# First attention of a fused two-layer block: order of the first statistics, place of the root, number of warming products, place of the sums over w1

### What is the reference?

```python
def _L0_xattn_ref(q, k, v, q_norm_w, k_norm_w, w_out):
    q = _rms_norm(q, q_norm_w)             # over all 256 columns
    k = _rms_norm(k, k_norm_w)             # over all 64 columns
    ...                                     # 16 query heads, 4 key heads, 16 wide
    q = q * cos + _rotate_half(q) * sin
    k = k * cos + _rotate_half(k) * sin
    scores = jnp.einsum('bgnqd,bgkd->bgnqk', qg, k) * scale
    scores = jnp.where(causal, scores, -1e+30)
    attn = softmax(scores)
    out = jnp.einsum('bgnqk,bgkd->bgnqd', attn, v)
    return out @ w_out.T

def _weight_quant(w):                       # w1 (1024 x 256), and w2 likewise
    scale = 1.0 / jnp.clip(jnp.mean(jnp.abs(w)), EPS, None)
    return jnp.clip(jnp.round(w * scale), -1.0, 1.0) / scale
def _bitlinear(x, w, b):
    return einsum(_act_quant(x), _weight_quant(w)) + b
...
x = x + tanh(g_xattn[0]) * _L0_xattn_ref(_layernorm(x), ctx, ctx, q_norm_w, k_norm_w, w_out)
x = x + tanh(g_ffn[0]) * _L0_ffn_ref(_layernorm(x), w1, b1, w2, b2)   # bitlinear, gelu, bitlinear
x = x + tanh(g_xattn[1]) * _L1_xattn_ref(_layernorm(x), ctx, ...)     # 16 latent heads
x = x + tanh(g_ffn[1]) * _L1_ffn_ref(_layernorm(x), ...)              # 64 experts, top 8
```

### Which lines change?

- The parameters are fetched ahead of ctx, and the identity tile of the transposes now comes by ScalarE's queue instead of SyncE's; the causal mask has a semaphore of its own.
- VectorE and ScalarE take the variance and root of x (queries) ahead of those of ctx (keys). The queries' normalisation multiplies by the weight first, without the root; the root is multiplied in during the rotation (scalar_tensor_tensor). GpSimd multiplies the keys by their weight ahead of the root, and VectorE takes over the last addition of the keys' rotation.
- TensorE turns the queries of sets 0 and 1, then the keys, then the queries of sets 2 and 3.
- 19 warming products at the start instead of 24.
- ScalarE's two sums over w1 stand behind the exponentials of the last set instead of behind those of sets 1 and 2; their product with ones and their scale follow the last set; the table load of the square root and the fold's copy stand ahead of the signs of w1; the 3 warming products stand between the two output products.

```diff
@@ -77,7 +77,8 @@
 CONSTS = (("cos0", HD), ("sin0", HD), ("cos0k", KT * HD), ("sin0k", KT * HD), ("ident", P), ("causal", T),
           ("cosk", KT * DC), ("sink", KT * DC), ("cosq", FCH * P), ("sinq", FCH * P))
 CONSTS_ROPE = 2 * HD + 2 * KT * HD
-CONSTS_EARLY = CONSTS_ROPE + P + T
+CONSTS_TURN = CONSTS_ROPE + P
+CONSTS_EARLY = CONSTS_TURN + T
 
 
 def offsets(table):
@@ -166,7 +167,7 @@
 FOLD_BANK = (7, 7, 7, 3, 4, 7, 5, 3, 4, 7, 6, 3, 1, 0, 6, 3)
 FOLD_BY_DVE = (7, 8, 9, 10, 13, 15)
 
-WARM = {"start": 24, "scores": 4, "attn": 3, "norm": 1, "gelu": 4, "y": 1, "router": 10}
+WARM = {"start": 19, "scores": 4, "attn": 3, "norm": 1, "gelu": 4, "y": 1, "router": 10}
 
 
 def folds_before(point):
@@ -418,7 +419,7 @@
         def _(sp):
             sp.dma_start(x_sb[:], x).then_inc(x_in, 16)
             sp.dma_start(c_sb[:, 0:CONSTS_ROPE], consts[:, 0:CONSTS_ROPE]).then_inc(rope_in, 16)
-            sp.dma_start(c_sb[:, CONSTS_ROPE:CONSTS_EARLY], consts[:, CONSTS_ROPE:CONSTS_EARLY]).then_inc(c_in, 16)
+            sp.dma_start(c_sb[:, CONSTS_TURN:CONSTS_EARLY], consts[:, CONSTS_TURN:CONSTS_EARLY]).then_inc(causal_in, 16)
             sp.dma_start(w_raw[:, 0], w1).then_inc(w1_in, 16)
             sp.dma_start(w_raw[:, 1], w2).then_inc(w2_in, 16)
             sp.dma_start(wout_sb[:], wout).then_inc(wout_in, 16)
@@ -463,18 +464,16 @@
             by_group = lambda a: a.unsqueeze(2).broadcast_to([P, KT, GROUPS, a.shape[-1]])
             grouped = lambda a: a[:].rearrange("p i (g d) -> p i g d", d=HD)
             g.wait_ge(ctx_in, 16)
+            g.wait_ge(par_in, 16)
+            own(nc.gpsimd.tensor_tensor(kn[:], ctx_sb[:], kw, ALU.mult))
             g.wait_ge(k_root, 1)
-            own(nc.gpsimd.tensor_tensor(kn[:], ctx_sb[:], rk[:, 1:].unsqueeze(2).broadcast_to([P, KT, DC]), ALU.mult))
-            g.wait_ge(par_in, 16)
-            own(nc.gpsimd.tensor_tensor(kn[:], kn[:], kw, ALU.mult))
+            own(nc.gpsimd.tensor_tensor(kn[:], kn[:], rk[:, 1:].unsqueeze(2).broadcast_to([P, KT, DC]), ALU.mult))
             g.wait_ge(rope_in, 16)
             nc.gpsimd.tensor_tensor(grouped(kr), grouped(kn), by_group(c0k), ALU.mult)
             for lo, other in ((0, hw), (hw, 0)):
                 last = nc.gpsimd.tensor_tensor(grouped(ktmp)[:, :, :, lo:lo + hw], grouped(kn)[:, :, :, other:other + hw],
                                                by_group(s0k[:, :, lo:lo + hw]), ALU.mult)
-            own(last)
-            g.wait_ge(strips_zero, 1)
-            nc.gpsimd.tensor_tensor(k_strips[:, :, :, 0:HD], grouped(kr), grouped(ktmp), ALU.add).then_inc(kr_ready, 1)
+            last.then_inc(k_turned, 1)
 
 
             own(nc.gpsimd.memset(v_strips[:], 0.0))
@@ -578,15 +577,15 @@
         @block.scalar
         def _(act):
             own = OwnSteps(act, act_own)
+            act.dma_start(par[:, 0:PARAMS_EARLY], params[:, 0:PARAMS_EARLY]).then_inc(par_in, 16)
             act.dma_start(ctx_sb[:], ctx.rearrange("(i p) d -> p i d", p=P)).then_inc(ctx_in, 16)
-            act.dma_start(par[:, 0:PARAMS_EARLY], params[:, 0:PARAMS_EARLY]).then_inc(par_in, 16)
+            act.dma_start(c_sb[:, CONSTS_ROPE:CONSTS_TURN], consts[:, CONSTS_ROPE:CONSTS_TURN]).then_inc(c_in, 16)
             act.wait_ge(ones_ready, 2)
             warm(ACT.Sqrt)
+            act.wait_ge(a_var, 1)
+            nc.scalar.activation(rk[:, 0:1], rkr[:, 0:1], ACT.Sqrt).then_inc(a_root, 1)
             act.wait_ge(k_var, 1)
             nc.scalar.activation(rk[:, 1:], rkr[:, 1:], ACT.Sqrt).then_inc(k_root, 1)
-
-            act.wait_ge(a_var, 1)
-            nc.scalar.activation(rk[:, 0:1], rkr[:, 0:1], ACT.Sqrt).then_inc(a_root, 1)
             act.wait_ge(par_in, 16)
             nc.scalar.activation(tg[:], param("g"), ACT.Tanh).then_inc(tg_ready, 1)
 
@@ -629,10 +628,12 @@
             for s in range(SETS + 1):
                 if s < SETS:
                     exps(s)
-                if s in (1, 2):
-                    absolutes(s - 1)
+                if s == SETS:
+                    absolutes(0)
                 if s >= 1:
                     evacuate_pT(s - 1)
+                if s == SETS:
+                    absolutes(1)
                 if s >= 2:
                     copy_folds(f"set {s - 1}")
 
@@ -641,11 +642,11 @@
                 return nc.scalar.activation(ternary[:, n * KD * HID + lo:n * KD * HID + hi], w_raw[:, n, lo:hi], ACT.Sign,
                                             bias=unround[:])
 
+            warm(ACT.Sqrt)
+            copy_folds("set 4")
             act.wait_ge(unround_ready, 1)
             signs(0, 1, 0, HID)
             signs(0, 2, HID, KD * HID).then_inc(wq_ready, 1)
-            warm(ACT.Sqrt)
-            copy_folds("set 4")
             act.wait_ge(b_var, 1)
             nc.scalar.activation(guard[:], var_eps[:], ACT.Sqrt, scale=(TINY / 127.0) ** 2)
             root(act, b_var, b_root)
@@ -815,16 +816,20 @@
             pe.wait_ge(ones_ready, 1)
             keep_clock(WARM["start"], bank[2])
             pe.wait_ge(c_in, 16)
+            pe.wait_ge(q_ready, 1)
+
+            def turn_queries(half):
+                for s in range(2 * half, 2 * half + 2):
+                    last = nc.tensor.transpose(bank[5 + half][:, s % 2 * P:(s % 2 + 1) * P],
+                                               q_strips[:, s].rearrange("p g d -> p (g d)"), ident)
+                last.then_inc(qT_ready, 1)
+
+            turn_queries(0)
             pe.wait_ge(kr_ready, 1)
             for i in range(KT):
                 last = nc.tensor.transpose(bank[4][:, i * P:(i + 1) * P], k_strips[:, i].rearrange("p g d -> p (g d)"), ident)
             last.then_inc(kT_ready, 1)
-            pe.wait_ge(q_ready, 1)
-            for s in range(SETS):
-                last = nc.tensor.transpose(bank[5 + s // 2][:, s % 2 * P:(s % 2 + 1) * P],
-                                           q_strips[:, s].rearrange("p g d -> p (g d)"), ident)
-                if s % 2 == 1:
-                    last.then_inc(qT_ready, 1)
+            turn_queries(1)
 
             strip = lambda g: slice(g * STRIP, (g + 1) * STRIP)
 
@@ -882,30 +887,31 @@
             def weight_sum(n):
                 pe.wait_ge(ones_ready, 2)
                 pe.wait_ge((w_abs_act, w_abs_dve)[n], 2)
+                if n == 1:
+                    pe.wait_ge(w_scale_ready, 1)
                 for half in range(2):
                     at = 2 * n + half
-                    last = nc.tensor.matmul(bank[1 + n][:, 0:1], ones[:], w_abs[:, at:at + 1], start=(half == 0), stop=(half == 1))
+                    last = nc.tensor.matmul(bank[2][:, n:n + 1], ones[:], w_abs[:, at:at + 1], start=(half == 0), stop=(half == 1))
                 last.then_inc(w_sum_ready, 1)
 
             for s in range(SETS + 1):
                 if s < SETS:
                     turn_probs(s, 0)
                     turn_probs(s, 1)
-                if s == SETS - 1:
-
-                    pe.wait_ge(negmax_ready, QH)
-                    weight_sum(0)
                 if s + 2 < SETS:
                     scores(s + 2)
                 if s >= 1:
                     values(s - 1)
                     folds(f"set {s}")
 
-            keep_clock(WARM["attn"], bank[1])
+            pe.wait_ge(negmax_ready, QH)
+            weight_sum(0)
             pe.wait_ge(wout_in, 16)
             for k in range(KD):
                 pe.wait_ge(oT_sb, k + 1)
                 last = nc.tensor.matmul(bank[1][:, 0:D], oT[:, k], wout_sb[:, k], start=(k == 0), stop=(k == KD - 1))
+                if k == 0:
+                    keep_clock(WARM["attn"], bank[5])
             last.then_inc(wout_done, 1)
             weight_sum(1)
             folds("norm")
@@ -1148,40 +1154,44 @@
         def _(dve):
             own = OwnSteps(dve, dve_own)
 
+            dve.wait_ge(x_in, 16)
+            own(nc.vector.bn_stats(stats[:], x_sb[:]))
+            own(nc.vector.bn_aggr(mv[:], stats[:]))
+            own(nc.vector.tensor_scalar(rkr[:, 0:1], mv[:, 1:2], 1.0 + EPS, EPS * EPS, ALU.mult, ALU.add))
+            nc.vector.reciprocal(rkr[:, 0:1], rkr[:, 0:1]).then_inc(a_var, 1)
             dve.wait_ge(ctx_in, 16)
             own(nc.vector.tensor_tensor(ksq[:], ctx_sb[:], ctx_sb[:], ALU.mult))
             own(nc.vector.tensor_reduce(rkr[:, 1:], ksq[:], AX.X, ALU.add))
             own(nc.vector.tensor_scalar(rkr[:, 1:], rkr[:, 1:], 1.0 / DC, EPS, ALU.mult, ALU.add))
             nc.vector.reciprocal(rkr[:, 1:], rkr[:, 1:]).then_inc(k_var, 1)
-            dve.wait_ge(x_in, 16)
-            own(nc.vector.bn_stats(stats[:], x_sb[:]))
-            own(nc.vector.bn_aggr(mv[:], stats[:]))
-            own(nc.vector.tensor_scalar(rkr[:, 0:1], mv[:, 1:2], 1.0 + EPS, EPS * EPS, ALU.mult, ALU.add))
-            nc.vector.reciprocal(rkr[:, 0:1], rkr[:, 0:1]).then_inc(a_var, 1)
-
+
+            dve.wait_ge(par_in, 16)
+            own(nc.vector.scalar_tensor_tensor(out=xn[:], in0=x_sb[:], scalar=mv[:, 0:1], in1=param("qw"),
```

(28 more changed lines are left out.)

### What does the profiler show before the change?

How to read it: one execution, slowest core, us unless ns; L and a number is a source line. 1 busy time by engine, 2 the same in 40 slices (tenths; PEclk the granted TensorE clock), 3 DMA queues, 4 the chain that set the end, 5 groups by cost and what they waited for, 6 DMA issues and landing times.

```text
span 135.0 us, 2634 instructions; the slowest of 8 cores (134.1 to 135.0 us)
## 1 busy us (share of the span) xinstructions
PE 122.7 (91%) x904; PEld 85.9 (64%) x904; DVE 87.8 (65%) x210; ACT 79.5 (59%) x192; POOL 41.5 (31%) x74
## 2 busy tenths in 40 slices
PE   6997689997969679999999999779999999999992
PEld 2353467764445557767766666438788888888880
DVE  0755975699985346778877944057567877878521
ACT  4336898497569353665554472476467767767230
POOL 4470000603910014797897997000000000000000
PEclk9999999999999999999999999999999999999999
DMA  4999999999999999999999970000000000000001
GB/s 100 171 290 312 346 331 312 330 333 313 335 332 299 336 357 324 333 323 309 331 339 322 322 289 30 5 0 0 0 2 0 0 5 0 0 0 0 0 0 39
DMA packets 6476, 25.21 MB, mean 187 GB/s; under 512 B 1088, under 2 KB 1600, under 8 KB 6208
## 3 DMA queue, kind: packets, MB, share of 16 engines
q1 hardware_dynamic: 6048, 24.83, 57.1%
q10 hardware_dynamic: 416, 0.23, 0.7%
HBM read 24.92 MB, written 0.13 MB: 186 GB/s over the span
## 4 chain that ended last, share of the span: by engine, by line
PE 76%; DVE 13%; ACT 4%; POOL 3%; issue 3%; DVEq 0%; POOLq 0%
PE pair_bank L1095 16%; PE pair_bank L1120 10%; PE pair_bank L812 7%; PE pair_bank L974 4%; PE pair_bank L1049 3%; PE pair_bank L985 3%; PE pair_bank L1040 3%; PE pair_bank L872 3%; PE pair_bank L1021 3%; PE pair_bank L1109 3%; PE pair_bank L1031 3%; PE pair_bank L767 2%; PE pair_bank L988 2%; PE pair_bank L852 2%; PE pair_bank L1007 2%
## 5 line engine op out<-in xcount | busy, mean ns | idle before, releaser
L812 PE MATMUL pair_bank<-filler 128*128 128x512 bf16 x47 | 14.1, 452 | 1.3 <-POOL filler L452 1.3
L1365 DVE TENSOR_TENSOR act_u<-silu,pair_bank 128x256 f32<-128x256 f32 x16 | 6.7, 421 | 9.2 <-ACT silu L738 9.2
L526 POOL TENSOR_TENSOR own_cos<-own_cos,partner_sin 128x384 f32<-128x384 f32 x7 | 7.0, 998 | 17.5 <-DVE partner_sin L1305 17.5
L675 ACT ACTIVATE probs_all<-pair_bank,lneg 128x256 f32<-128x256 f32 x16 | 7.5, 470 | 7.3 <-DVE lneg L1313 7.3
L556 ACT ACT_TABLE_LOAD x8 | 10.3, 1283 | 1.9 <-issue 1.7
L738 ACT ACTIVATE silu<-pair_bank 128x256 f32<-128x256 f32 (+1 forms) x17 | 6.2, 373 | 7.5 <-PE pair_bank L1095 7.5
L812 PEld LDWEIGHTS pair_bank<-filler 128*128 128x128 bf16 x47 | 5.1, 113 | 8.8 <-issue 4.8
L974 PE MATMUL pair_bank<-hT,query_raw 128*128 128x128 f32 x64 | 8.7, 279 | 1.2 <-DVE hT L1288 0.6
L748 ACT COPY actT<-pair_bank 128x256 f32<-128x256 f32 x16 | 6.0, 373 | 5.6 <-PE pair_bank L1109 5.6
L974 PEld LDWEIGHTS pair_bank<-hT,query_raw 128*128 128x128 f32 x64 | 7.8, 192 | 1.7 <-issue 1.7
L367 POOL TENSOR_TENSOR own_low<-own_quads,w_high 128x256 fp32r<-128x256 f32 x12 | 8.8, 757 | 0.0
(11 more groups left out here) (226 smaller groups left out, 318.1 us busy)
## 6 DMA issues: line engine op xcount, KB each, us to landing
fold_raw<-experts SPq DMA_DIRECT2D x6, 768.0 KB, 26.1
fold_raw<-fold_w SPq DMA_DIRECT2D x8, 512.0 KB, 15.9
query_raw<-query_w SPq DMA_DIRECT2D x8, 448.0 KB, 19.0
own_quads<-experts SPq DMA_DIRECT2D x4, 768.0 KB, 20.5
query_raw<-experts SPq DMA_DIRECT2D x4, 768.0 KB, 19.0
w_raw<-w SPq DMA_DIRECT2D x2, 1024.0 KB, 10.4
w_raw<-experts SPq DMA_DIRECT2D x2, 768.0 KB, 19.8
par<-params SPq DMA_DIRECT2D x1, 640.0 KB, 20.4
```

The source lines that it names most:

```text
L526: nc.gpsimd.tensor_tensor(own_cos[p % 2][:], own_cos[p % 2][:], partner_sin[p % 2][:], ALU.add).then_inc(roped, 1)
L675: last = nc.scalar.activation(probs[p % 4][:, j], bank[j][:, 0:T], ACT.Exp, bias=lneg[:, h:h + 1], accum_out=lsum[:, h:h + 1])
L812: nc.tensor.matmul(free_bank, filler[:, 0:P], filler[:], start=True, stop=True)
```

### How long did it take before?

| | before |
|---|---|
| time, 3 runs | 137.84 us (137.02 to 138.22) |
| profiled execution: its time, and span of its slowest core | 136.81 us, 135.0 us |
| spans of the 8 cores, granted clock | 134.1 to 135.0 us, 0.999 to 1.000 |
| busy: PE, DVE, ACT, POOL | 91%, 65%, 59%, 31% |
| chain that ended last: PE, DVE, ACT, POOL, issue | 76%, 13%, 4%, 3%, 3% |
| 0 to 10 us: PE, DVE, ACT, POOL busy | 10.00, 4.28, 3.65, 5.74 us |
| 10 to 30 us | 17.49, 14.26, 15.80, 2.21 us |
| 30 to 45 us | 12.56, 12.48, 10.93, 5.15 us |

### Faster or slower?

Slower: a run takes 0.72% more time than it did.

The changed kernel takes 138.25 us (median of 20 executions, 137.19 to 138.78) against 137.03 us for the kernel before on the same chips: 1.0072 times as long, 95% interval 1.0052 to 1.0092. By that ratio it is slower by about 1.0 us; the medians are 1.2 us apart.

The account below looks back on a forecast made before the run. Latency was taken to bound the path up to the MLP, TensorE the later stages. 0.7 + 0.7 - 0.9 = 0.5 us, taken as 0.7 us faster for an early landing of x, gave 137.1 us, range 136.0 to 138.2 us.

Parts of the forecast that it names:

- They (the keys), not the warming, release TensorE: At the start: keys ready near 8.9 us, after warming ends about 8.4 us, so keys release TensorE; scores 0.7 us earlier.
- Fewer warming products: At the start: one costs 0.2 us once the clock is up; five fewer end the warming about 8.4 us.
- The start: Warming products and statistics up to the first scores, which were to come 0.7 us earlier.
- The later stages: Stages after the quantisation step: bound by TensorE, they were to hand the gain through.
- Attention +0.7 us: First attention: without the first sum over w1 ahead of the copy TensorE waited for, 0.7 us of 1.04 us comes back.
- signs and root -0.9 us: Behind attention: w1's later scale delays signs to near 32.2 us and root to 32.6 us, giving back 0.9 us.
- The slower case named: Signs and root slip another microsecond as w1's sums reach TensorE late, while keys eat the start's gain: 138.6 us.
- The three terms: Start 0.7 us, attention 0.7 us, and late signs and root -0.9 us, summed to 0.5 us faster.
- early landing of x: At the start: remaining uncertainty was taken to lean towards x landing early, raising the gain from 0.5 to 0.7 us.

### Why was the prediction wrong?

The forecast was 137.1 us, 0.7 us faster than 137.84 us, the median of three executions; measured were 138.25 us, 1.2 us slower than the 137.03 us of the kernel before on the same chips. The main cause: the change fetches the identity tile (64 KB, which TensorE needs for its transposes) by ScalarE's queue, where it shares the DMA engines with w1 instead of standing ahead of it. That transfer moved alone into the kernel before made it 1.0065 times as long, as much as the whole change (1.0072); the changed kernel with that transfer alone moved back took 136.45 us, 0.9951 times the kernel before.

1. **"They (the keys), not the warming, release TensorE": the step that failed.** The prediction had the keys ready near 8.9 us and the scores 0.7 us earlier. The keys came at 8.5 to 8.7 us, better than thought, but the transposes also need the identity tile. It landed 7.5 us after its issue on core 7 and 8.9 us on core 2 (5.7 us before, with three times the bytes), and TensorE started at 9.17 and 10.58 us. Over eight cores it landed after 4.3 to 8.9 us, before after 4.4 to 6.5 us, and five cores waited for it. The diff showed the move; the prediction left it out of the sum. With w1 and what stands behind it held back until the tile had landed, the tile needed 3.5 to 4.7 us on the same queue: the traffic beside it is the cause, not the queue. The Trainium skill, page "DMA: Bandwidth & Descriptors", section "Queues, rings and completion order", says that SyncE and ScalarE each own a ring on each of the same 16 DMA engines, that an engine takes one ring's descriptors in order, and that it alternates between rings packet by packet. By that, a small tile in the other ring takes turns with w1 where in the same ring it went first; the landing times agree. The alternation itself is in no trace here.

2. **One core was forecast, the slowest of eight is measured.** In the profiled execution seven cores ended as before and one 2 us later; over the executions it was now one core, now another. "Full clock" is a mean granted clock of at least 0.993 over the span, "low" one below. Taking each execution's slowest core among those at full clock, and averaging, gives 135.16 us before, 135.66 us changed, 134.65 us with the tile moved back: against that last kernel 1.0 us is lost without any fall of the clock. With all cores counted, the changed kernel's mean rises to 136.34 us: another 0.7 us comes with the cores at low clock (25 records of 160). The wait and the clock are not cleanly parted by this, as a late core can also be one whose clock falls.

3. **The price of a pause was counted as its length.** Fewer warming products were valued at 0.2 us each and nothing else. On core 2 of the changed kernel TensorE stood still for 3.51 us, and the granted clock then averaged 0.6 until 15 us: the scores took 1.24 us instead of 0.71 and four warming products 1.87 us instead of 1.04. The Trainium skill, page "TensorE: Matmul & The Clock Gate", section "Part 1: The HAM clock gate (the "warmup" mystery)", has it that the throttled state is the default and that activity releases it; the trace agrees, with a fall behind the pause and a recovery under work. With 24 products again and the tile still late the kernel took 137.98 us, so the missing products are not the cause; they are at most part of the price. Nor does a pause decide alone: with the tile moved back one core paused for 1.81 us and kept its clock.

4. **The start, freed of the tile: the size a little too large, the mechanism read from one core.** Forecast were 0.7 us; with the tile moved back the first scores started 0.52 us earlier in the mean of eight cores, and the mean span at full clock fell from 134.65 to 134.12 us. The later stages did hand the gain through, as said. But that the keys waited for the warming products, by about 1 us, was true of core 7 alone; on five cores the keys released TensorE in the kernel before already, and on two both ended within 0.2 us. And with the tile moved back it was the queries, not the keys, that released it on seven of eight. That the sizes agree is in part luck.

5. **Attention +0.7 us, signs and root -0.9 us: near balance, as forecast, but one term was left out and one too large.** From the first scores to the normalised output of the last set the changed kernel needs 26.92 - 10.29 = 16.63 us on core 7 instead of 27.98 - 10.52 = 17.46 us: 0.8 us gained, as forecast. To the update of x it is 28.94 - 10.29 = 18.65 us instead of 29.55 - 10.52 = 19.03 us, so only 0.4 us are left. The move of the three warming products between the two output products was given no term: the second one starts at 28.31 us, 1.1 us after its operand is ready, and 0.65 us of that are theirs (27.66 to 28.31 us). From the update of x to the quantisation step it is 2.53 us instead of 2.10 us, 0.4 us lost instead of 0.9 us: the signs end at 31.18 us, not near 32.2 us. Net 21.18 against 21.13 us. That the signs now hold the root shows in the step's line: it waits 0.46 us for `rstd`. What the sum also left out is the clock. With tile and sums both in their old places the kernel was about 1 us slower than with the tile alone moved back, though equal at full clock (134.06 and 134.12 us); 14 of 80 core records had a low clock against 1.

6. **The slower case named** (signs late, keys late, 138.6 us) came near the time by luck, as the mechanism was another: the signs ended 1.0 us earlier than even the main forecast had them, and the keys came at 8.5 to 8.7 us. The three terms made 0.5 us; the 0.2 us added to them for an early landing of x had nothing behind it, and x landed 3.1 us after its issue in the mean of eight cores, before 2.8 us.

Still open is why the new order of the statistics with the old sums loses the clock in 14 (19 warming products) or 7 (24) of 80 core records, where the kernel before, with the same sums, does in 3 of 248 records taken beside the one and 2 of 96 beside the other. The profile that caught it shows a 0.91 us idle time behind a run of short ones, but another core with the same idle time kept its clock, and the kernel before has this idle time too. Open is also on which cores the tile comes late: the landing times were read in one execution of each kernel.

### What carries over to other kernels?

When a diff moves a transfer to another queue, ask what stood behind it in the old one: here the tile ahead of w1 in one queue landed after 4.4 to 6.5 us, in a queue beside it after 4.3 to 8.9 us, and the slowest core sets the time. Check every operand of the first instruction that the path starts with, constants too, for when it lands. In a program on several cores judge a change by the spans and clocks of all cores over many executions; seven good cores in a profile say little when the slowest counts. And read on every core what releases the first instruction: it was not the same one on all.

### What did the runs show of the hardware?

- The same 64 KB, issued at the same moment on the same queue, landed after 3.5 to 4.7 us over eight cores with w1 and what follows it held back, and after 4.3 to 8.9 us with them beside it.
- In the first 7 us the row of the granted clock reads 1.00 on core 7 while the warming products' loads stand 0.43 us apart, and 0.2 us from 7.17 us on, with the row still at 1.00: at the start the pace of the products tells the level (512 columns in 0.43 us are 1.2 GHz), and that column does not.
- A fall of the clock early in the kernel, behind a pause of 3.51 us, cost its core 0.7 us against a core that kept it.
- TensorE idled 1.81 us ahead of its first transposes on one core and kept its full clock. On another core, in another kernel, it idled 1.77 us and the clock fell, but only 2 us after the pause had ended. Behind 0.91 us with shorter pauses ahead of it the clock fell on one core and not on its neighbour. The last pause's length alone did not decide it.
